# A graph attention layer in four super-tiles: prologue and first boundary reordered, x added by VectorE, another split of the last relu

## What was changed

- In the prologue the reduction behind the bias is taken one group of matmuls earlier (`LOW_AT` 3 instead of 4), into bank 7; ScalarE copies one half of `cp` and VectorE the other; VectorE normalises the last group after that; ScalarE works the exponent `vf` ahead of two relus.
- VectorE makes one more block of weights ahead of the first `g_low`, closes the sum `mean_rows` two blocks later, and from block 5 on makes `g_low` ahead of the weights of the same block.
- The first super-tile ends with one block in quarters instead of two (`LAST0`). ScalarE's copy stands behind one `test_bits` of the new super-tile instead of three (`COPY_AT` 1 instead of 5), in all super-tiles; VectorE's addition in the second super-tile stands behind two blocks instead of three.
- x is added to the ELU by VectorE (in block 21) instead of GpSimd; GpSimd still starts the store.
- In the last super-tile ScalarE works the relu of the first and the third quarter, VectorE that of the second and the fourth; GpSimd adds x to three quarters, and the fourth is worked on VectorE alone.

```diff
--- before.py
+++ after.py
@@ -63,15 +63,15 @@
     FP16_TOP = 65000.0
     GB = 2
     GB0 = 4
-    LOW_AT = 4
+    LOW_AT = 3
     LAST = 4
-    LAST0 = 2
+    LAST0 = 1
     WARM = 30
     WARM_TURN = (6, 14, 10)
     AHEAD = 8
-    COPY_AT, ELU_AT, ADD_AT, OUT_AT = 5, (9, 11, 13, 15), 2, 20
+    COPY_AT, ELU_AT, ADD_AT, OUT_AT = 1, (9, 11, 13, 15), (2, 1, 2, 2), 20
     TINY = 2.0 ** -76
     MEAN = 2.0 ** -4
     TINY_BLOCK = T - LAST - 1
...
@@ -325,18 +327,18 @@
             with pool.Fori(0, S - 1) as s:
-                pool.wait_ge(elu_ready, s + 1)
-                nc.gpsimd.tensor_tensor(res[:, :, :], en[:, :, :], xs[:, bass.ds(s * ST, ST), :],
-                                        ALU.add).then_inc(en_free, 1)
                 pool.wait_ge(en_free, s + 1)
                 pool.dma_start(out_v[:, bass.ds((s + 1) * ST - ST, ST), :], res[:, :, :]).then_inc(out_done, 16)
                 pool.wait_ge(out_done, s * 16 + 16)
             pool.wait_ge(xm_ready, 1)
-            for k in range(4):
+            for k in range(3):
                 b = slice(k * QB, (k + 1) * QB)
-                pool.wait_ge(last_relu, k + 1)
+                if k == 1:
+                    pool.wait_ge(last_relu, 1)
+                else:
+                    pool.wait_ge(act_relu, k // 2 + 1)
                 nc.gpsimd.tensor_tensor(res[:, b, :], res[:, b, :], xm[:, b, :], ALU.add).then_inc(relu_x, 1)
             general = chosen(pool)
             with pool.If(general == 1):
@@ -395,8 +397,6 @@
                 if g >= 2:
                     pe.wait_ge(h_act, g - 1)
-                if g == LOW_AT + 2:
-                    pe.wait_ge(bias_ready, 1)
                 for k in range(GT):
                     last = nc.tensor.matmul(ps[:, 2 + 2 * (g % 2) + k // 2, (k % 2) * HC:(k % 2 + 1) * HC],
                                             yT[:, g % 2, k * P:(k + 1) * P], ww[:, :], start=True, stop=True)
@@ -411,7 +411,8 @@
                 if g == LOW_AT:
                     pe.wait_ge(low_ready, 1)
-                    nc.tensor.transpose(ps[:, 3 + 2 * (LOW_AT % 2), 512 - P:512], low[:, :].to_broadcast([P, P]),
+                    pe.wait_ge(c_dve, 1)
+                    nc.tensor.transpose(ps[:, 7, 0:P], low[:, :].to_broadcast([P, P]),
                                         ident[:, :]).then_inc(low_turned, 1)
             def products(s, first, jb, banks, ends=False):
@@ -447,7 +448,8 @@
                     for jb in range(T - (LAST0 if first else LAST), T):
                         products(s, first, jb, range(quarter * QB, (quarter + 1) * QB), quarter == 3)
-            pe.wait_ge(c_copied, 2)
+            pe.wait_ge(c_act, 1)
+            pe.wait_ge(c_dve, 1)
             pe.wait_ge(yT_ready, G)
             for jb in range(GB0):
                 products(0, True, jb, EARLY_BANKS)
@@ -465,7 +467,7 @@
                 products(0, True, jb, LATE_BANKS[1], True)
             for jb in range(GB0, T - LAST0, GB):
                 for half in range(2):
-                    for k in range(GB):
+                    for k in range(min(GB, T - LAST0 - jb)):
                         products(0, True, jb + k, range(half * HB, (half + 1) * HB), half == 1)
             quarters(0, True)
             with pe.Fori(1, S) as s:
@@ -573,17 +575,19 @@
             read_h(2)
             deviations(5)
             rectify(4)
+            act.wait_ge(c_turned, 1)
+            nc.scalar.copy(cp[:, 0:SH], ps[:, 6, :]).then_inc(c_act, 1)
             rectify(5)
             read_h(3)
-            rectify(6)
-            rectify(7)
             act.wait_ge(bias_ready, 1)
             nc.scalar.activation(vf[:, 0:RUN_GROUPS * GT], hs[:, 0:RUN_GROUPS * GT, NS2], ACT.Exp, bias=bias_v[:, :],
                                  scale=-1.0).then_inc(v_ready, 1)
+            rectify(6)
+            read_h(4)
             act.wait_ge(consts_ready, 1)
             g_high(0)
-            read_h(4)
+            rectify(7)
             g_high(1)
             read_h(5)
             g_high(2)
@@ -595,12 +599,13 @@
             nc.scalar.activation(vf[:, RUN_GROUPS * GT:T], hs[:, RUN_GROUPS * GT:T, NS2], ACT.Exp, bias=bias_v[:, :],
                                  scale=-1.0).then_inc(v_ready, 1)
             g_high(4)
+            g_high(5)
             act.wait_ge(mean_mm, 1)
             nc.scalar.mul(mean_rows[:, 0:F], ps[:, 4, 0:F], MEAN).then_inc(mean_hi, 1)
             act.wait_ge(rows_turned, 1)
             nc.scalar.copy(c_rows, ps[0:T - ST, 5, 0:P]).then_inc(rows_ready, 1)
-            for t in range(GB0 + 1, AHEAD):
+            for t in range(GB0 + 2, AHEAD):
                 g_high(t)
             def copy_high(s):
@@ -661,6 +666,11 @@
                 if k >= 1:
                     act.wait_ge(rt_ready, (S - 1) + k)
+                    if k == 1 or k == 3:
+                        act.wait_ge(out_done, 16 * (S - 1))
+                        for b in range((k - 1) * QB, k * QB):
+                            last = nc.scalar.activation(res[:, b, :], acc[:, b, 0:F], ACT.Relu, scale=rt[:, b:b + 1])
+                        last.then_inc(act_relu, 1)
                     for b in range((k - 1) * QB, k * QB):
                         last = nc.scalar.activation(en[:, b, :], acc[:, b, 0:F], ACT.Exp, scale=rt[:, b:b + 1])
                     last.then_inc(exp_ready, 1)
@@ -722,11 +732,6 @@
                     last = nc.vector.tensor_scalar(xn[:, g % XN, k, :], xs[:, t, :], mv[:, t, 0:1],
                                                    rstd[:, t:t + 1], ALU.subtract, ALU.mult)
                 last.then_inc(xn_dve, 1)
-
-            def c_copy(n):
-
-                dve.wait_ge(c_turned, n + 1)
-                nc.vector.tensor_copy(cp[:, n * SH:(n + 1) * SH], ps[:, 6 + n, :]).then_inc(c_copied, 1)
             def split(n, b):
@@ -769,19 +774,20 @@
             aggregate(5)
             normalise(6)
             shifts(5)
-            normalise(G - 1)
             dve.wait_ge(h_act, RUN_GROUPS)
             nc.vector.tensor_reduce(low[:, :], hs[:, 0:RUN_GROUPS * GT, NS2], AX.X, ALU.min).then_inc(low_ready, 1)
-            c_copy(0)
-            c_copy(1)
+            dve.wait_ge(c_turned, 2)
+            nc.vector.tensor_copy(cp[:, SH:SC], ps[:, 7, :]).then_inc(c_dve, 1)
+            normalise(G - 1)
             dve.wait_ge(low_turned, 1)
-            step(nc.vector.tensor_reduce(runmin[:, :], ps[:, 3 + 2 * (LOW_AT % 2), 512 - P:512], AX.X, ALU.min))
+            step(nc.vector.tensor_reduce(runmin[:, :], ps[:, 7, 0:P], AX.X, ALU.min))
             nc.vector.tensor_scalar(bias_v[:, :], runmin[:, :], LOGSCALE, None, ALU.add).then_inc(bias_ready, 1)
             def weights(s, jb, first):
                 if first and jb == 0:
-                    dve.wait_ge(c_copied, 2)
+                    dve.wait_ge(c_act, 1)
+                    dve.wait_ge(c_dve, 1)
                 if first and jb == WR - 3:
                     dve.wait_ge(xT_ready, G)
@@ -818,25 +824,27 @@
             weights(0, 0, True)
             weights(0, 1, True)
+            weights(0, 2, True)
             g_low(0)
             g_low(1)
-
-            weights(0, 2, True)
+            weights(0, 3, True)
             g_low(2)
             dve.wait_ge(yT_ready, G)
             step(nc.vector.reduce_sum(ysum[:, G:G + 1], ysum[:, 0:G], AX.X))
             nc.vector.tensor_copy(square[:, :], ysum[:, G:G + 1].to_broadcast([P, P])).then_inc(ysum_ready, 1)
-            weights(0, 3, True)
             g_low(3)
+            weights(0, 4, True)
+            g_low(4)
             split(2, slice(ST, T))
-
-            dve.wait_ge(mean_hi, 1)
-            nc.vector.scalar_tensor_tensor(mean_rows[64:P, 0:F], ps[64:P, 4, 0:F], MEAN, mean_rows[64:P, 0:F],
-                                           ALU.mult, ALU.subtract).then_inc(mean_ready, 1)
-            for jb in range(GB0, T):
+            for jb in range(GB0 + 1, T):
+                g_low(jb)
                 weights(0, jb, True)
-                g_low(jb)
+                if jb == GB0 + 1:
+
+                    dve.wait_ge(mean_hi, 1)
+                    nc.vector.scalar_tensor_tensor(mean_rows[64:P, 0:F], ps[64:P, 4, 0:F], MEAN, mean_rows[64:P, 0:F],
+                                                   ALU.mult, ALU.subtract).then_inc(mean_ready, 1)
             def add_low(s):
@@ -846,12 +854,13 @@
                     b = slice(half * HB, (half + 1) * HB)
                     nc.vector.tensor_tensor(acc[:, b, :], acc[:, b, :], ps[:, b, D:2 * D], ALU.add).then_inc(acc_ready, 1)
-            with dve.Fori(1, S) as s:
+            def super_tile(s, add_at):
+
                 for jb in range(T):
                     weights(s, jb, False)
-                    if jb == ADD_AT:
+                    if jb == add_at:
                         add_low(s - 1)
-                    if jb == ADD_AT + 1:
+                    if jb == add_at + 1:
                         dve.wait_ge(acc_ready, s * 2)
```

(45 more changed lines are left out.)

## The program it belongs to

```python
# x: (4096, 128) f32, adj: (4096, 4096) int32 of 0 and 1, W: (128, 128), a: (256, 1)
h = jnp.maximum(_layernorm(x, axis=-1), 0.0)
hw = h @ W
s1 = hw @ a[:128, 0]
s2 = hw @ a[128:, 0]
e = leaky_relu(s1[:, None] + s2[None, :], negative_slope=0.2)
scores = where(adj > 0, e, -9e15)
attention = softmax(scores, axis=1)
out = x + elu(attention @ hw)
```

## Baseline

| | before |
|---|---|
| time, median of 3 runs (lowest to highest) | 214.35 us (214.3 to 215.94) |
| the profiled execution's own time | 214.69 us |
| its span in the profile | 213.0 us |
| TensorE matmuls busy | 197.0 us (92%) |
| VectorE busy | 199.1 us (93%) |
| ScalarE busy | 168.1 us (79%) |
| GpSimd busy | 24.3 us (11%) |
| chain that ended last | TensorE 45%, VectorE 32%, issue 15%, DMA 3% |
| L809, weights of a block on VectorE, mean | 1328 ns |
| L329, x added on GpSimd, 3 times, mean | 2364 ns |
| idle time of L435 (wide matmuls) behind VectorE's L847 | 2.3 us |

### Its profile

One profiled execution on the slowest core, in us unless ns is written; L12 is line 12 of the kernel. 1 busy time (PEld: TensorE's weight loads), 2 busy tenths in 40 slices (PEclk: granted clock), 3 DMA queues, 4 the chain that ended last, 5 costly groups with the idle time before them and its releaser, 6 DMA issues.

```text
span 213.0 us, 5922 instructions
## 1 busy us (share of the span) xinstructions
PE 197.0 (92%) x2251; PEld 178.7 (84%) x2251; DVE 199.1 (93%) x302; ACT 168.1 (79%) x272; POOL 24.3 (11%) x44
## 2 busy tenths in 40 slices
PE   6879699999999879999999999999999999999980
PEld 6769597888888769999999899998998999989970
DVE  1888879999999999999999899999999999999994
ACT  2266769999999999999961699999904999994051
POOL 1585011000000000003200000005000000050023
PEclk9999999999999999999999999999999999999998
DMA  5999955999999999999999999999999999702002
GB/s 153 362 416 417 421 237 198 371 415 422 417 418 418 414 423 415 418 418 417 416 418 420 416 420 417 412 418 356 380 404 421 408 390 391 300 5 93 0 0 100
DMA packets 20497, 73.25 MB, mean 344 GB/s; under 512 B 2420, under 2 KB 2688, under 8 KB 20352
## 3 DMA queue, kind: packets, MB, share of 16 engines
q1 hardware_dynamic: 19440, 69.74, 81.9%
q0 software_dynamic: 608, 3.16, 3.9%
q10 hardware_dynamic: 432, 0.13, 0.3%
HBM read 70.91 MB, written 2.11 MB: 343 GB/s over the span
## 4 chain that ended last, share of the span: by engine, by line
PE 45%; DVE 32%; issue 15%; DMA 3%; POOL 2%; ACT 1%; DVEq 1%; SPq 0%; POOLq 0%
PE ps L435 26%; DVE w L809 22%; PE ps L438 13%; PE ps L401 3%; DMA xs<-in_x 3%; DVE gs L816 3%; POOL w L316 1%; PE ps L362 1%; DVE en L861 1%; DVE w L802 1%; DVE w L805 1%; DVE res L892 1%; ACT w L530 1%; DVE acc L883 1%; DVE acc L847 1%
## 5 line engine op out<-in xcount | busy, mean ns | idle before, releaser
L435 PE MATMUL ps<-gs,w 128*128 128x258 f16 x1024 | 175.0, 273 | 4.0 <-DVE acc L847 2.3
L438 PE MATMUL ps<-gs,w 128*128 128x129 f16 x1024 | 173.6, 220 | 0.0
L809 DVE SCALAR_TENSOR_TENSOR w<-cp,cqp,ring 128x1024 f32<-128x1024 int32 (+1 forms) x124 | 158.1, 1328 | 0.8 <-DVE en L861 0.5
L557 ACT ACTIVATE junk<-ring 128x2048 bf16<-128x2048 int32 x64 | 121.3, 1895 | 1.7 <-issue 1.7
L435 PEld LDWEIGHTS ps<-gs,w 128*128 128x128 f16 x1024 | 99.9, 98 | 20.5 <-DVE gs L816 4.4
L438 PEld LDWEIGHTS ps<-gs,w 128*128 128x128 f16 x1024 | 100.0, 98 | 0.5
L329 POOL TENSOR_TENSOR res<-en,xs 128x1024 f32<-128x1024 f32 x3 | 7.1, 2364 | 145.9 <-DVEq L864 145.9
L613 ACT COPY acc<-ps 128x516 f32<-128x516 f32 x6 | 3.4, 583 | 14.5 <-PE ps L438 14.5
L557 ACT ACTIVATION_READ_ACCUMULATOR junk<-ring (+1 forms) x64 | 11.9, 186 | 0.0
L816 DVE SCALAR_TENSOR_TENSOR gs<-hs,vf,gs 128x129 f16<-128x129 f32 x32 | 11.0, 344 | 0.9 <-ACT gs L547 0.9
L698 DVE BATCH_NORM_STATS2 bst<-xs 128x6 f32<-128x128 f32 x32 | 6.9, 276 | 5.1 <-DMA xs<-in_x 4.9
(11 more groups left out here) (80 smaller groups left out, 77.0 us busy)
## 6 DMA issues: line engine op xcount, KB each, us to landing
ring<-in_adjT SPq DMA_DIRECT2D x128, 512.0 KB, 8.3
xs<-in_x SPq DMA_DIRECT2D x3, 512.0 KB, 6.8
cp<-c_scratch POOLq DMA_DIRECT2D x1, 1536.0 KB, 9.3
out<-res POOLq DMA_DIRECT2D x3, 512.0 KB, 4.8
xs<-in_x SPq DMA_DIRECT2D x2, 256.0 KB, 3.8
out<-res SPq DMA_DIRECT2D x2, 256.0 KB, 2.0
wT_sb<-in_wT ACTq DMA_DIRECT2D x1, 64.0 KB, 4.5
ww<-in_W ACTq DMA_DIRECT2D x1, 64.0 KB, 6.2
```

Of the source, the lines that this page charges most:

```text
L435: nc.tensor.matmul(ps[:, i, 0:2 * D], hi, gs[:, jb, :], start=(jb == 0), stop=False)
L438: last = nc.tensor.matmul(ps[:, i, 0:D], lo, gs[:, jb, 0:D], start=False, stop=(jb == T - 1))
L557: nc.scalar.activation(junk[:, pair % 2, :, :], ring[:, k:k + 2, :], ACT.Square, bias=-0.5, accum_out=bits[:, bass.ds(s * (T // 2) + pair, ...
L809: nc.vector.scalar_tensor_tensor(w[:, jb % WR, :], cp[:, bass.ds(s * SC, SC)], cqp[:, jb, 1:2], ring[:, jb % R, :], ALU.max, ALU.mult).the ...
```

## Measured

New time over old: 0.9742, so faster.

The kernel after the change took 209.11 us (median of 4 runs, 208.77 to 209.76), beside 214.32 us before it (214.28 to 215.94): ratio 0.9742, 95% interval 0.9691 to 0.9793. The profiled execution has a span of 208.1 us, 4.9 less than the 213.0 of before.

A forecast was written before the change was run, and what follows sets the result against it. From 78 us on TensorE was taken as the bound, before that VectorE's pace and the boundary. Restart 3.7, x 0.3 and last quarter 0.5 sum to 4.5 us, so 214.35 becomes about 209.9 us, range 208.0 to 212.5.

The forecast's parts named there:

- the first boundary: Between first and second super-tile: with VectorE done earlier and ScalarE's copy up to 4 us sooner, TensorE restarts about 3.7 us sooner.
- VectorE's 2.5 us in the first super-tile: VectorE ends the first super-tile 2.5 us sooner: one `cp` copy, the `mean_rows` wait, an idle gap, shorter `g_high` waits.
- TensorE starts the second super-tile as soon as the first is done: At the first boundary: ScalarE's copy behind one test comes up to 4 us sooner, so TensorE can start without waiting.
- x on VectorE, counted at 0.3 us: Adding x on VectorE instead of GpSimd gains 0.9 us of VectorE's time per super-tile, but 0.3 us in all.
- TensorE bounds there, so I count 0.3 us in all: Step for x on VectorE: TensorE is the bound, so VectorE's 0.9 us per super-tile yields only 0.3 us in all.
- The last quarters, counted at 0.5 us: At the end of the kernel, in the last quarter: less GpSimd work and fewer hand-overs gain 0.5 us.
- GpSimd's 0.83 us and two hand-overs go, for about 0.3 us more on VectorE: Step for the last quarter: dropping GpSimd's 0.83 us and two hand-overs costs VectorE about 0.3 us, gaining 0.5 us.
- The strongest other side: ScalarE's added work delays TensorE's first product 2 us; deferred tests make VectorE bound, 1.2 us per super-tile: 216 us; slower, 0.05.

## Review

### Why the prediction was right, and where a size was wrong

The prediction was 209.9 us in a range of 208.0 to 212.5; 209.11 was measured.

**The main cause: the first boundary.** The prediction had TensorE restart 3.7 us sooner. In the traces it did by 3.99 us (76.01 to 72.02), and counted from a row behind the last wait for x, which came 0.37 us later after the change, by 4.36. Of these, 1.01 us are already there at TensorE's first wide matmul, and 3.35 us come between it and the restart. For the 3.35 two things had to come together. Counted from TensorE's first wide matmul, the restart came at 49.36 us before, at 48.16 with the new boundary alone in the kernel before, at 48.51 with the old boundary in the kernel after, and at 46.01 with all of the change. One part takes 1.20 us off, the other 0.85, both 3.35: the boundary needs ScalarE's copy and then VectorE's addition, and each part alone is stopped by the other engine. With nothing but the copy put back behind three tests the kernel took 212.67 us instead of 208.86 on the same chip, so the copy's place alone is worth 3.8 us once VectorE is early. Of that, 2.5 us are the restart, and the rest is a lower clock behind the longer wait, which most executions of that kernel show and the prediction didn't foresee. The traced execution of the kernel before shows no such fall, but others of it probably had one (last section).

**The first wide matmul, 1.01 us sooner.** The prediction had no term for it. By the program and the rows, it comes from ScalarE. Before, TensorE waited 2.00 us ahead of the last 16 small matmuls of the prologue, for a bank that ScalarE read out only at 24.12, behind two relus, the exponent `vf` and a `g_high`. After, ScalarE reads it out ahead of `g_high` and of the last relu, at 22.43, and TensorE waits 0.75 us ahead of the last 8. The 1.0 us is the same in all traces with the new prologue, beside both with the old one. Which part of the new prologue gives it wasn't tried apart.

**VectorE's 2.5 us in the first super-tile.** The mechanism was right and the size too small: it started the first weights of the second super-tile at 68.67 instead of 71.48, 2.8 us sooner, or 3.2 counted from behind the last wait for x. One of two copies of `cp` (0.64 us), the wait of 1.17 us in front of `mean_rows`, an idle 0.46 ahead of the bias and two waits of 0.43 for `g_high` are gone from the trace; these add up to 3.1 us.

**TensorE starts the second super-tile as soon as the first is done.** Not quite: it still waits 1.12 us for copy and addition, where it waited 1.88.

**x on VectorE, counted at 0.3 us: this term was mis-sized.** The mechanism held: GpSimd's addition holds VectorE up by 2.1 us, the same addition on VectorE costs 1.2 (1.14 from start to start). The step that failed is "TensorE bounds there, so I count 0.3 us in all". The third and fourth super-tiles gained 0.44 and 0.42 us, and with x put back on GpSimd the kernel after took 210.46 us instead of 208.86 to 209.11: 1.55 us in its stretches, as the second super-tile then loses 0.69 too. TensorE had 92% of the span, but at each boundary it takes VectorE's addition, and VectorE came to it late: 0.38 us at the third boundary before, nothing after. At the second boundary before, TensorE's rows show no wait, and VectorE itself waited 0.8 us for ScalarE's copy: TensorE's late restart had given it a lead. The gain of one part thus depends on the other: with the new boundary alone, TensorE waited 0.42 us there, and 0.68 of the 1.20 us were lost again in the second super-tile. That the loss sits on VectorE at all agrees with the Trainium skill, page SBUF — State Buffer, section "SBUF: two separate sides": it calls the port pair that GpSimd and a VectorE operation with two SBUF inputs share an exclusive lock, under which one blocks and the two don't share. The trace has 7.01 us for four weights beside the addition and 4.87 without.

**The last quarters, counted at 0.5 us: wrong, this term gives nothing and hides a loss.** From the first copy behind the last super-tile to the end it took 9.91 us before and 9.86 after. With the old split in the kernel after it took 9.44, so the new split takes 0.42 us. The other 0.47 I put down to VectorE, which with x off GpSimd starts its last addition 0.51 us behind the last copy where it was 0.95 before; with the new split this arrival gives nothing, as the stretch is 9.86 us with x on either engine. The step that failed is "GpSimd's 0.83 us and two hand-overs go, for about 0.3 us more on VectorE". From VectorE's last addition to the end of its last output it took 2.58 us with the new split and 2.57 with the old one, so the last link is no shorter: VectorE's own two multiply-adds take 0.80 us where its relu took 0.48, and the maximum and the output of the third quarter stand in the link too. The loss lies ahead of it. With ScalarE working the first relu, GpSimd's addition falls beside VectorE's relu of the second quarter, which takes 0.96 us instead of 0.48, and VectorE is 0.83 us instead of 0.51 behind the last copy.

The sum came near because misses cancelled, which is luck: the restart gave 4.36 us where 3.7 was counted and x 0.86 where 0.3 was, but the end 0.05 where 0.5 was. Together these are 5.27 us, beside 5.2 between the medians of the runs; the forecast was 4.5.

**The strongest other side didn't come.** ScalarE's added work didn't delay the first wide matmul (26.01 us, 26.65 before), and the tests deferred at each boundary made no engine wait: ScalarE stands idle for the copies anyway (4.75 and 2.08 us at the second boundary before, 6.20 and 2.08 after), and VectorE and TensorE show no wait for a block of the ring.

### What to carry to other kernels

Where one stage hands over through two engines in turn, look for both arrivals: a part that makes one early shows little until the other is early too, so parts should be tried together as well as alone. Don't price a move off GpSimd by the busy engine's share of the span, but by the lead that the other engine has at the next hand-over, and count what GpSimd's own operation costs VectorE while it runs (2.1 us for one of 128x1024 elements here). Before counting on a shorter last link, add up all that now stands in it, and look at where the new order of the links before it makes two engines meet. And count a stretch that starts behind an input from the last wait for that input: here this turned 3.99 us into 4.36, and showed the 1.0 us that no term had.

### What the runs showed of the hardware

- A long wait of TensorE can cost more than its length. In the two traces with ScalarE's copy put back behind three tests, once with the whole old boundary and once alone, it waited 3.63 and 3.62 us. Its granted clock fell to 1.2 GHz, in one about 1.2 us after the restart and in the other about 0.9 us before it, and the super-tile lost 1.66 and 2.84 us; in the traces with 1.88 and 1.12 us it stayed at 2.4 GHz. It doesn't fall each time: the fastest executions of these two kernels (211.5 and 211.36 us) had mean granted clocks of 0.996 and 0.997 and lie 2.5 us over the kernel after, which is the later restart alone, and the others, up to 214.13 us, had 0.976 to 0.991. That the time between them comes from the moment of the fall is an inference; only one execution of each was traced.
- The kernel before has such executions too: 7 of 20 on one chip and 6 of 11 on another took 215.6 to 216.3 us at mean granted clocks of 0.987 to 0.990, the rest 214.0 to 214.7 at 0.994 to 0.999. With the new boundary alone in the kernel before it was 3 of 10 (215.3 us, 0.983 to 0.990). In 22 executions with the new prologue and the early copy, 10 of them of the kernel after, none was under 0.991. None of the slower executions was traced, so where the clock fell in them stays open. The first boundary isn't the only candidate: with the new boundary alone TensorE waits only 1.2 us there, near the 1.12 of the kernel after, and the two kernels that show the fall share the prologue with the wait of 2.00 us.
- GpSimd's addition of 128x1024 fp32 shows 2.36 us each time in the trace before, and 3.46 for the first of three in two others, with VectorE's loss the same (2.1 us), so VectorE's own rows are the better measure of what it costs.
- The same stretches of one kernel repeat to 0.05 us between two runs, while the arrival of x shifts the first wide matmul by over 1 us (24.66 to 26.01 for one kernel); counted from behind the last wait for x it comes at 12.34 and 12.45. Differences of 0.4 us can thus be read from stretches where times of whole runs don't resolve them.
